# Group norm's inverse roots: ScalarE square root, VectorE reciprocal and Newton step instead of GpSimd powers

**Profile.** The page is one execution under the profiler, slowest core; times in us unless marked ns, Lnnn a source line. Parts: engine busy times, 40 slices in busy tenths (PEclk is TensorE's granted clock), DMA queues, the critical chain, the costliest instruction groups (busy, mean ns, idle before and its releaser), DMA issues.

```text
span 1352.6 us, 23236 instructions
## 1 busy us (share of the span) xinstructions
PE 1207.8 (89%) x8064; PEld 1079.9 (80%) x8064; DVE 940.0 (69%) x1847; ACT 525.1 (39%) x955; POOL 628.8 (46%) x455
## 2 busy tenths in 40 slices
PE   2968989989989899899897839999999999999994
PEld 1957978878879788788796639899998888899994
DVE  4556586676675775856756528888888888888883
ACT  2333133241331241423312125555555555555552
POOL 6035244362372553524514223555555555555553
PEclk9978999999989999899998959999999999999998
DMA  7750011020110010100002014565555655665551
GB/s 236 190 114 16 1 36 44 1 70 10 33 47 1 31 39 1 55 11 16 13 1 78 25 59 139 152 176 169 166 162 162 166 167 170 172 167 165 162 163 21
DMA packets 51939, 122.14 MB, mean 90 GB/s; under 512 B 9724, under 2 KB 36106, under 8 KB 43679
## 3 DMA queue, kind: packets, MB, share of 16 engines
q1 hardware_dynamic: 32191, 101.40, 23.7%
q0 software_dynamic: 19680, 19.82, 8.0%
HBM read 90.78 MB, written 33.36 MB: 92 GB/s over the span
## 4 chain that ended last, share of the span: by engine, by line
PE 60%; DVE 23%; issue 7%; ACT 5%; POOL 2%; DMA 1%; ACTq 1%; SPq 0%; DVEq 0%; POOLq 0%
PE bank L1057 56%; DVE heh L1030 8%; DVE hel L1032 4%; DVE an L962 3%; ACT he L679 3%; DVE W2l L1023 3%; PE bank L1293 1%; PE bank L1184 1%; DVE small L706 1%; ACT W2h L662 1%; PE bank L1275 1%; PE bank L1251 1%; PE bank L1210 1%; DVE a L948 0%; DVE small L930 0%
## 5 line engine op out<-in xcount | busy, mean ns | idle before, releaser
L679 ACT ACTIVATE he<-bank,B 128x308 f32<-128x308 f32 x256 | 129.1, 518 | 221.5 <-PE bank L1057 134.7
L506 POOL DMA_INDIRECT out<-yw,meta x96 | 182.1, 1897 | 34.2 <-issue 30.8
L1057 PE MATMUL bank<-heh,W2h 128*128 128x308 f32 x512 | 173.1, 338 | 14.6 <-DVE hel L1032 5.0
L1030 DVE CAST heh<-he 128x308 fp32r<-128x308 f32 x256 | 146.8, 573 | 48.7 <-ACT he L679 48.7
L490 POOL TENSOR_TENSOR W2l<-W,W2h 128x1024 fp32r<-128x1024 f32 x32 | 107.5, 3359 | 133.4 <-ACT W2h L662 133.4
L1057 PE MATMUL bank<-xeh,W1h 128*128 128x308 f32 x512 | 159.9, 312 | 1.1 <-DVE xel L1010 1.1
L792 DVE TENSOR_TENSOR sm<-bank,const 128x512 f32<-128x512 f32 x128 | 85.8, 688 | 103.8 <-PE bank L1057 103.8
L1057 PE MATMUL bank<-xel,W1h 128*128 128x308 f32 x512 | 156.2, 305 | 0.0
L1057 PE MATMUL bank<-xeh,W1l 128*128 128x308 f32 x512 | 155.9, 305 | 0.0
L1057 PE MATMUL bank<-hel,W2h 128*128 128x308 f32 x512 | 155.3, 303 | 0.0
L1057 PE MATMUL bank<-heh,W2l 128*128 128x308 f32 x512 | 154.9, 302 | 0.0
(11 more groups left out here) (181 smaller groups left out, 2744.3 us busy)
## 6 DMA issues: line engine op xcount, KB each, us to landing
W<-w SPq DMA_DIRECT2D x64, 1024.0 KB, 5.2
xe<-pl SPq DMA_DIRECT2D x1, 10062.0 KB
xr<-xe SPq DMA_DIRECT2D x32, 314.4 KB
pe_tab<-positions SPq DMA_DIRECT2D x8, 512.0 KB, 4.6
out<-hf SPq DMA_DIRECT2D x8, 512.0 KB, 3.2
out<-yw,meta POOLq DMA_INDIRECT x96, 5.0
Win<-w_in SPq DMA_DIRECT2D x1, 1364.0 KB
xe<-pl,slot POOLq DMA_INDIRECT x64, 2.4
```

The lines of the kernel that those rows point to most:

```text
L506: pool.indirect_dma_start(out, bass.IndirectOffsetOnAxis(ap=meta[b][0:SR[j], j, 0:1].bitcast(i32), axis=0), yw[0:SR[j], j, :], None, compu ...
L679: act.activation(he[:, m % 2, :], bank[m % 4][:, 0:C], ACT.Gelu, bias=B1_col(e, m)).then_inc(h1_taken, 1)
L1030: dve.tensor_copy(heh[:, m, :], he[:, m % 2, :]).then_inc(heh_set, 1)
L1057: return pe.matmul(o, l, r, start=start, stop=stop, skip_group_check=loose)
```

**Timings so far.**

| | before |
|---|---|
| time, median of three runs | 1356.39 us (1353.99 to 1357.51) |
| span of the profiled execution | 1352.6 us |
| TensorE busy | 1207.8 us, 89% |
| VectorE busy | 940.0 us, 69% |
| ScalarE busy | 525.1 us, 39% |
| GpSimd busy | 628.8 us, 46% |
| mean granted clock of TensorE, of full speed | 0.958 |
| chain that ended last | PE 60%, DVE 23%, issue 7%, ACT 5%, POOL 2% |

**Task.**

```python
scores = jnp.einsum('bhnd,bhmd->bhnm', q, k) * hd ** (-0.5)
ret = jnp.einsum('bhnm,bhmd->bhnd', scores * Dmat, v)
ret = ret.transpose(0, 2, 1, 3)
mu = jnp.mean(ret, axis=-1, keepdims=True)
var = jnp.mean((ret - mu) ** 2, axis=-1, keepdims=True)
gn = ((ret - mu) / jnp.sqrt(var + EPS)).reshape(B, S, D) * gn_w + gn_b
gate = jax.nn.silu(xn @ wg + bg)
h = gate * gn @ wo + bo
x = x + h
```

**Patch.** The mean of squares, the root and its inverse are computed as follows. VectorE, after the third sum of squares, makes variance plus epsilon for all 64 columns. ScalarE takes one square root of 64 columns after its last Silu of the pass. VectorE, after the last product split, takes the reciprocal r, and refines it by r (1.5 - 0.5 v r r) in four operations. GpSimd's six operations of a pass are gone.

```diff
...
         st_h, st_2, st_3 = (tiny(24).rearrange("p (j n) -> p j n", j=J) for _ in range(3))
         mv_h, mv_2, mv_3 = (tiny(8).rearrange("p (j n) -> p j n", j=J) for _ in range(3))
         ve_h, r1, va_h, r2, ve_2, r_2, ve_3, r_3, dl, ed, den, wt1 = (tiny(J) for _ in range(12))
-        gsum, gvar, grst = (tiny(64) for _ in range(3))
+        gsum, gvar, grst, gstd, gnew = (tiny(64) for _ in range(5))
         pos, slf, over = (tiny(J * 2) for _ in range(3))
 
 
...
             pool.memset(euler[:, :], float(np.e)).then_inc(consts_set, 1)
             pool.memset(ones[:, :], 1.0).then_inc(consts_set, 1)
             pool.memset(oacc[:, :], 0.0).then_inc(consts_set, 1)
-            pool.wait_ge(consts_set, 4)
+            pool.memset(eps[:, :], EPS).then_inc(consts_set, 1)
+            pool.wait_ge(consts_set, 5)
             pool.wait_ge(in_small, 16 * 5)
             head(0, 0)
             head_roots(0, 0)
...
                 if ahead:
                     head(s + 1, 1 - par)
                     head_roots(s + 1, 1 - par)
-                if first:
-                    for n, (lo, hi) in enumerate(HEADS_NORMED):
-                        wait_apart(pool, gvar_set, NN * s + n + 1)
-                        gv = gvar[:, H * lo:H * hi]
-                        pool.tensor_scalar(gv, gv, 1.0 / HD, EPS, ALU.mult, ALU.add).then_inc(gve_set, 1)
-                        wait_apart(pool, gve_set, NN * s + n + 1)
-                        pool.tensor_tensor(grst[:, H * lo:H * hi], gv, half[:, 0:H * (hi - lo)], ALU.pow).then_inc(grst_set, 1)
                 if second:
                     for i in range(2):
                         v, t = ve_3[:, 2 * i:2 * i + 2], 2 * p + i + 1
...
                     squares(2)
                 u(5)
                 if first:
+                    wait(act, gve_set, s + 1)
+                    act.activation(gstd, gvar, ACT.Sqrt, bias=eps[:, 0:1], scale=1.0 / HD).then_inc(gstd_set, 1)
                     for m in range(KD):
                         wait(act, gnT_full, KD * s + m + 1)
                         act.activation(gnT[:, m, :], bank[m][:, :], ACT.Identity,
...
                     lo, hi = HEADS_NORMED[n]
                     wait(dve, sq_set, NN * s + n + 1)
                     if n == 0:
-                        wait(dve, grst_set, NN * s)
+                        wait(dve, grst_set, 5 * s)
                     dve.tensor_reduce(gvar[:, H * lo:H * hi],
                                       sq[:, 0:hi - lo, :].rearrange("p j (h d) -> p (j h) d", h=H), AX.X, ALU.add).then_inc(gvar_set, 1)
+                    if n == NN - 1:
+                        wait(dve, gvar_set, NN * (s + 1))
+                        dve.tensor_scalar(gnew, gvar, 1.0 / HD, EPS, ALU.mult, ALU.add).then_inc(gve_set, 1)
 
                 if first:
                     place_rows(s)
...
                 glu(5)
                 split(5)
                 if first:
+                    wait(dve, gstd_set, s + 1)
+                    dve.reciprocal(grst, gstd).then_inc(grst_set, 1)
+                    wait(dve, grst_set, 5 * s + 1)
+                    dve.tensor_tensor(gnew, gnew, grst, ALU.mult).then_inc(grst_set, 1)
+                    wait(dve, grst_set, 5 * s + 2)
+                    dve.tensor_tensor(gnew, gnew, grst, ALU.mult).then_inc(grst_set, 1)
+                    wait(dve, grst_set, 5 * s + 3)
+                    dve.tensor_scalar(gnew, gnew, -0.5, 1.5, ALU.mult, ALU.add).then_inc(grst_set, 1)
+                    wait(dve, grst_set, 5 * s + 4)
+                    dve.tensor_tensor(grst, grst, gnew, ALU.mult).then_inc(grst_set, 1)
+                    wait(dve, grst_set, 5 * s + 5)
                     for n, (lo, hi) in enumerate(HEADS_NORMED):
-                        wait(dve, grst_set, NN * s + n + 1)
                         dve.tensor_tensor(gn[:, lo:hi, :].rearrange("p j (h d) -> p (j h) d", h=H),
                                           ret[:, lo:hi, :].rearrange("p j (h d) -> p (j h) d", h=H),
                                           grst[:, H * lo:H * hi].unsqueeze(2).to_broadcast([P, H * (hi - lo), HD]),
```

More of the change, by code:

```diff
@@ L117, in build @@
         euler = sb("euler", [P, J])
+        eps = sb("eps", [P, 1])
         q_tab = const[:, K_Q:K_K].rearrange("p (m n) -> p m n", m=KD)
@@ L177, in build @@
         idf = sb("idf", [P, J, 2])
-        small = sb("small", [P, 360])
+        small = sb("small", [P, 488])
         off = [0]
@@ L227, in build @@
         ret_full, ret_taken = sem("ret_full"), sem("ret_taken")
-        gsum_set, xc_set, sq_set, gvar_set, gve_set, grst_set, gn_set = (
-            sem(n) for n in ("gsum_set", "xc_set", "sq_set", "gvar_set", "gve_set", "grst_set", "gn_set"))
+        gsum_set, xc_set, sq_set, gvar_set, gve_set, gstd_set, grst_set, gn_set = (
+            sem(n) for n in ("gsum_set", "xc_set", "sq_set", "gvar_set", "gve_set", "gstd_set", "grst_set", "gn_set"))
         gnT_full, gnT_taken, gg_set = sem("gnT_full"), sem("gnT_taken"), sem("gg_set")
@@ L701, in _ @@
             dve.tensor_copy(tokf[:, :], tok0).then_inc(strict_set, 1)
-            dve.wait_ge(consts_set, 4)
+            dve.wait_ge(consts_set, 5)
             def stats(x, st, mv, done, n_bn):
@@ L1053, in _ @@
             pe.wait_ge(strict_set, 3)
-            pe.wait_ge(consts_set, 4)
+            pe.wait_ge(consts_set, 5)
             def mm(o, l, r, start, stop, loose=False):
```

**Predicted.** VectorE's chain on TensorE's path was taken to bound the change: 2.5 us over seven passes plus 1.35 us in the first, 3.9 us slower in sum, giving 1360.3 us, between 1356.5 and 1366.5 us.

**Outcome.** The edit hardly moved the run time (+0.46%).

The changed kernel takes 1361.25 us (median of four runs, 1360.95 to 1363.08), the kernel before 1355.57 us (median of four, 1353.99 to 1357.51). The ratio is 1.0046, with a 95% interval of 1.0032 to 1.0060: slower by 5.7 us by the medians, and by 4.3 to 8.1 us by that interval. The profiled executions lie further apart, 8.7 us in span; that of the changed kernel was the longest of its four.

A forecast was written before the change was run, and what follows sets the result against it.

The forecast's parts named there:

- VectorE's chain: Before the scaling of the normed rows: reciprocal and four dependent operations at 0.25 us each plus 0.1 us handover, 1.35 us.
- removing GpSimd's powers frees nothing: Attention stage, before the scaling: GpSimd's three powers end before VectorE is ready for them, so removing them gains nothing.
- the two table loads of a pass are hidden: ScalarE, 1.28 us a load: root done before VectorE asks, Silu's reload ahead of the gate taken by slack.
- The slack: Middle pass, before the transposes: TensorE has 0.99 us to spare, so 0.36 us of the 1.35 us reaches it.
- the added multiply-add might cost up to 0.1 us a pass: VectorE, before the last-but-one product: the added operation may cost up to 0.1 us more a pass.

**Why the prediction came close, and where it was too low.**

The main cause of the loss is VectorE's chain, reciprocal and four dependent operations between VectorE's last split of a gated product and the scaling of the normed rows. It lasts 1.58 us and stands on TensorE's path in all eight passes: with these five operations alone added to the kernel before, GpSimd's powers kept and no root on ScalarE, the kernel took 1361.32 us, as the change did (1361.25 us, from 1355.57 us). The forecast of 1360.3 us came within 1.0 us of that partly by luck: it started from 1356.39 us, the median of three runs, 0.8 us above the median of four, and the loss itself was put at 3.9 us and measured 5.7 us.

- **That removing GpSimd's powers frees nothing** held. In the middle pass of the kernel before, the last power ended at 446.21 and VectorE began the scaling at 447.29, behind its own product split. The run with the chain added kept the powers and lost as much as the change, so their removal gave nothing back.
- **That the two table loads of a pass are hidden** held. With root and loads alone added to the kernel before, the ratio was 1.000 (0.999 to 1.0009). The load for the root runs in ScalarE's idle time before VectorE asks. The one for Silu comes after ScalarE's wait for TensorE and delays the gate, but TensorE works on other products meanwhile, and none of its waits in the stage is for the gate or the keys. The Trainium skill, "ScalarE: Activation LUTs", section "What ACT_TABLE_LOAD costs", puts a load at about 1283 ns and a drain of about 1380 ns beside it, 2.66 us for every switch. This trace agrees on the load (1.28 us) and shows no drain: the Silu ended at 448.82, the load ran from 448.84, and the root began at 450.13, 1.31 us after the Silu. The measurement decides here.
- **The term that was mis-sized is the chain.** It was put at five times 0.25 us and 0.1 us of handover to the scaling, 1.35 us. It measured 1.58 us, with no separate handover to be seen: the four operations take 0.23 to 0.26 us from start to start, as estimated, but the reciprocal takes 0.57 us up to the next start. It had been priced by a reciprocal of 4 columns, 0.18 us, in which its cost per column doesn't show.
- **The slack was taken too large.** Slack is the time by which TensorE comes to the transposes later than it could; what fits into it costs nothing. It was read as the 0.99 us between the end of the scaling and the transposes. In the changed kernel, where TensorE waits for the scaling, the transposes begin 0.06 to 0.13 us after the scaling's end, 0.13 us in the middle pass, so about 0.87 us of the slack could be used there: 1.58 - 0.87 = 0.71 us a pass, where 0.36 us was predicted. The trace has 0.70 us a pass on average, 4.9 us in seven passes, and 1.60 us in the first. Together that is 6.5 us, against the 3.9 us predicted; the run times differ by 5.7 us, with an interval of 4.3 to 8.1 us. A difference of two near numbers doubles when each is off by a little.
- **That the added multiply-add might cost up to 0.1 us a pass** is not shown by a run of its own. In the middle pass VectorE's idle time before the last gated product shrank from 0.85 to 0.57 us, and the reciprocal began 7.03 us after the third mean reduction, where the scaling had begun 7.04 us after it. So the trace shows no cost of it.

With the Newton step left out the chain is 0.57 us, inside the slack, and the kernel took 1357.39 us; with four operations more it took 1370.94 us, one further microsecond for each of eight passes and 1.6 us elsewhere, most of it in one stretch where the granted clock averaged 0.57 (mostly 1.2 instead of 2.4 GHz). Both fit a chain that is free up to the slack and paid in full beyond it. Without the Newton step the first pass paid the chain's 0.57 us, and each of the seven others about 0.16 us that no wait for VectorE explains: TensorE's own products were slower, as told below. In the change itself those 0.16 us are hidden, since TensorE waits for VectorE at the end of the same stretch.

**What to carry to other kernels.**

Work taken from an engine that nobody waits for gives nothing: here 94 us of GpSimd's time. And a few tiny operations on the engine that hands over to TensorE can cost more than long ones elsewhere: price each by its own operation and number of columns, count the dependent starts, and set the sum against the slack less the handover. A reciprocal is not the price of a product. When the gain or loss is a small difference of two such numbers, give it a range in which each of them may be off by a fifth; here the chain was 17% above its estimate and the slack 12% below.

**What the runs showed of the hardware.**

VectorE's reciprocal grows steeply with its columns. In one pass of the changed kernel (timeline of VectorE), at 4 columns:

```profile
479.02 0.18 DVE L1005 RECIPROCAL small<-small 128x4 f32<-128x4 f32 x1
...
479.31 0.16 DVE L1008 TENSOR_TENSOR pl<-small 128x4 f32<-128x4 f32 x1
```

At 64 columns they are 0.54 and 0.23 us (0.57 us from the reciprocal's start to the next): 60 columns more cost a reciprocal 0.36 us, 6.0 ns each, and a product 0.07 us, 1.2 ns each. The Trainium skill, "VectorE: DVE Perf Modes", section "First, the fixed hardware budget", says that the reciprocal runs on the same pipe as an addition, as an iterative divide with a repeat count of 8. The trace shows a reciprocal dearer than a product, at five times the cost per column; it does not show what inside the engine makes it so.

A tile of 4 bytes a partition that nothing uses, added to the kernel before ahead of other tiles, slowed TensorE's products of 256 columns in the first half of the feed-forward's second product from 0.114 to 0.119 us from start to start, at a granted clock of 1.00 (2.4 GHz) in both kernels. The kernel took 2.7 us longer by the medians (0.8 to 3.4 us by the interval of the ratio); 1.2 us of that lie in this stretch. That the later tiles moved is a guess, as no run shows their addresses. It cannot be the only cause: in the kernel before, the products of the second half already started 0.118 us apart in the first seven of their eight passes, at the same clock. With the reciprocal alone and no tile of its own for epsilon they took 0.1176 us in the first half, though with VectorE's chain added, with the same tiles in the same sizes, they took 0.114 us. What sets the rate stays open.
